# Building a kernel's tables in wide instructions instead of one instruction for each tile and part

## The diff under test

VectorE multiplies the four tiles of a step by their factors in two wide instructions (one for each part, `products`, into an f32 buffer `prod` that lies in `xn`, with room for three steps), ScalarE copies all 1032 columns to f16 in one instruction (`tables_hi`), and VectorE subtracts this from the products in one instruction (`tables_lo`). The products run two steps ahead: those of steps 0 and 1 stand before the first signs, those of step 2 before the first `tables_lo`. In the first superstep ScalarE makes 2 or 3 of a step's four sign tiles (`BUILD_SIGNS`) instead of 1 or 2; step 0 keeps its single tile.

```diff
@@ -67,6 +67,8 @@
     FIRST = 8 + RING
     LEAD = RING - 1
     ACT_SIGNS = (1, 2)
+    BUILD_SIGNS = (2, 3)
+    PRODS = 3
     DIVIDE = 6
     EVICT = 9
     AHEAD = 16 + DIVIDE + RING
@@ -110,6 +112,8 @@
         res = sb("res", [P, 4, F])
         H = sb("H", [P, TILES, F + 3])
         s_col, t_col = H[:, :, S], H[:, :, T_]
+        prod = xn[:].rearrange("p t f -> p (t f)")[:, 0:PRODS * 2 * K * PAD].rearrange(
+            "p (r x k f) -> p r x k f", r=PRODS, x=2, k=K)
         small = sb("small", [P, SMALL])
         W_sb = small[:, 0:F]
         b_col, a_cols, ab_bc = small[:, F:F + 1], small[:, F + 1:F + 3], small[:, F + 3:F + 4]
@@ -180,6 +184,7 @@
         AC_logs = sem("AC_logs")
         AC_ready = sem("AC_ready")
         D_ready = sem("D_ready")
+        prod_ready = sem("prod_ready")
         tables_hi_ready = sem("tables_hi_ready")
         raw_in = [sem(f"raw_in{i}") for i in range(RING)]
         raw_by_pool = [sem(f"raw_by_pool{i}") for i in range(RING)]
@@ -336,14 +341,11 @@
 
             def tables_hi(c):
 
-                for t in range(K * c, K * c + K):
-                    for part in range(2):
-                        last = nc.scalar.activation(BD[:, t, part, 0, :], H[:, t, 0:PAD], ACT.Copy,
-                                                    scale=BD_col[:, part, t:t + 1])
-                last.then_inc(tables_hi_ready, 1)
-
-            act.wait_ge(H_ready, H_GROUPS)
-            act.wait_ge(BD_ready, 1)
+                act.wait_ge(prod_ready, c + 1)
+                nc.scalar.activation(BD[:, K * c:K * c + K, :, 0, :],
+                                     prod[:, c % PRODS].rearrange("p x k f -> p k x f"),
+                                     ACT.Copy).then_inc(tables_hi_ready, 1)
+
             tables_hi(0)
             spread_s(4)
             spread_s(5)
@@ -388,7 +390,7 @@
                         bytes_of(m, r - lag, first=build and r - lag < RING)
                     act.wait_ge(steps_used, 8 * m + (r + 1))
                     act.sem_inc(act_gate, 1)
-                    signs_of(r % 8, r, m + r // 8, ACT_SIGNS[r % 2])
+                    signs_of(r % 8, r, m + r // 8, (BUILD_SIGNS if build else ACT_SIGNS)[r % 2])
                     if build and r < 7:
                         tables_hi(r + 1)
                     if r == EVICT:
@@ -399,9 +401,9 @@
 
                 act.wait_ge(AC_ready, 1)
                 tables_hi(1)
-                signs_of(1, 1, 0, ACT_SIGNS[1])
+                signs_of(1, 1, 0, BUILD_SIGNS[1])
                 bytes_of(0, 0, first=True)
-                signs_of(2, 2, 0, ACT_SIGNS[0])
+                signs_of(2, 2, 0, BUILD_SIGNS[0])
                 tables_hi(2)
                 bytes_of(0, 1, first=True)
                 tables_hi(3)
@@ -602,6 +604,17 @@
             V.scalar_tensor_tensor(out=flag[:, 0:1], in0=glob[:, 2:3], scalar=SPREAD, in1=vec[:, 8:9],
                                    op0=ALU.is_le, op1=ALU.mult).then_inc(flag_ready, 1)
 
+            def products(c):
+
+                for part in range(2):
+                    last = V.tensor_tensor(prod[:, c % PRODS, part], H[:, K * c:K * c + K, 0:PAD],
+                                           BD_col[:, part, K * c:K * c + K].unsqueeze(2).to_broadcast([P, K, PAD]),
+                                           ALU.mult)
+                last.then_inc(prod_ready, 1)
+
+            dve.wait_ge(BD_ready, 1)
+            products(0)
+            products(1)
             signs_of(0, 0, 0, (1, 2, 3)).then_inc(dve_signs, 1)
             dve.wait_ge(*converted(7))
             turn(0, 7)
@@ -615,14 +628,10 @@
 
                 def tables_lo(c):
 
-                    dve.wait_ge(BD_ready, 1)
                     dve.wait_ge(tables_hi_ready, c + 1)
-                    for t in range(K * c, K * c + K):
-                        for part in range(2):
-                            last = V.scalar_tensor_tensor(out=BD[:, t, part, 1, :], in0=H[:, t, 0:PAD],
-                                                          scalar=BD_col[:, part, t:t + 1], in1=BD[:, t, part, 0, :],
-                                                          op0=ALU.mult, op1=ALU.subtract)
-                    last.then_inc(D_ready, 1)
+                    V.tensor_tensor(BD[:, K * c:K * c + K, :, 1, :],
+                                    prod[:, c % PRODS].rearrange("p x k f -> p k x f"),
+                                    BD[:, K * c:K * c + K, :, 0, :], ALU.subtract).then_inc(D_ready, 1)
 
                 def turn_next(m, parity, r):
 
@@ -643,10 +652,14 @@
 
                     c, ss = r % 8, m + r // 8
                     dve.wait_ge(steps_used, 8 * m + (r + 1))
-                    signs_of(c, r, ss, range(ACT_SIGNS[c % 2], K)).then_inc(dve_signs, 1)
+                    signs_of(c, r, ss, range((BUILD_SIGNS if build else ACT_SIGNS)[c % 2], K)).then_inc(dve_signs, 1)
                     if turned and r != EVICT:
                         turn_next(m, parity, r - lag)
                     if build:
+                        if c + 2 < C:
+
+                            dve.wait_ge(D_ready, c)
+                            products(c + 2)
                         tables_lo(c)
                         dve.wait_ge(D_ready, c + 1)
                     if c == 0:
@@ -698,6 +711,7 @@
 
 
                 dve.wait_ge(AC_ready, 1)
+                products(2)
                 tables_lo(0)
                 step(0, 0, 1, build=True, turned=False)
                 turn_next(0, 0, 0)
```

## The program it belongs to

```python
def reference(x, adj, W_w, W_b, a_src, a_dst, a_b):    # x 4096 x 128 f32, adj 4096 x 4096 int32 (0 or 1)
    h = jnp.maximum(_layernorm(x, axis=-1), 0.0)
    H = h @ W_w.T + W_b
    e = (H @ a_src)[:, None] + (H @ a_dst)[None, :] + a_b
    e = jnp.where(adj == 0, -jnp.inf, e)
    e = jnp.where(e >= 0, e, 0.2 * e)
    return x + jax.nn.softmax(e, axis=1) @ H
```

## Baseline

| | before |
|---|---|
| median of 3 runs (lowest to highest) | 328.44 us (326.06 to 331.04) |
| profiled execution: time, span | 326.95 us, 325.2 us |
| busy: TensorE, VectorE, ScalarE, GpSimd | 268.4, 275.1, 236.3, 85.0 us |
| high halves of the tables on ScalarE (64 instructions) | 19.5 us busy |
| low halves of the tables on VectorE (64 instructions) | 17.4 us busy |
| transfers | 71.62 MB, mean 220 GB/s |

### Profiler output for the unedited kernel

The page is one execution under the profiler, slowest core; times in us unless marked ns, Lnnn a source line. Parts: engine busy times, 40 slices in busy tenths (PEclk is TensorE's granted clock), DMA queues, the critical chain, the costliest instruction groups (busy, mean ns, idle before and its releaser), DMA issues. The chain is left out here.

```text
span 325.2 us, 6989 instructions
## 1 busy us (share of the span) xinstructions
PE 268.4 (83%) x2230; PEld 225.7 (69%) x2230; DVE 275.1 (85%) x668; ACT 236.3 (73%) x282; POOL 85.0 (26%) x148
## 2 busy tenths in 40 slices
PE   0725976867678998999999899999998999999950
PEld 0723862756557876888888678887887788888840
DVE  3869783989999879999998899999979999999450
ACT  3063778999997979797997879788879899454020
POOL 0045000112121325143532443243426212002020
PEclk9985995989999999999999999999999999999995
DMA  7999999698898999999999999999999993000101
GB/s 194 246 248 245 240 234 258 169 232 205 208 215 179 239 305 310 309 255 296 309 298 254 299 291 278 255 286 288 287 297 295 303 292 109 13 0 0 32 4 33
DMA packets 23456, 71.62 MB, mean 220 GB/s; under 512 B 4880, under 2 KB 5008, under 8 KB 23440
## 3 DMA queue, kind: packets, MB, share of 16 engines
q1 hardware_dynamic: 15120, 44.19, 51.8%
q0 software_dynamic: 8320, 27.27, 31.0%
HBM read 69.34 MB, written 2.10 MB: 220 GB/s over the span
## 5 line engine op out<-in xcount | busy, mean ns | idle before, releaser
L901 PE MATMUL ps<-BD,hi_mask 128*128 128x258 f16 x1024 | 231.5, 273 | 20.1 <-DVE hi_mask L584 16.7
L903 PE MATMUL ps<-BD,lo_mask 128*128 128x258 f16 x1024 | 231.6, 275 | 0.0
L901 PEld LDWEIGHTS ps<-BD,hi_mask 128*128 128x128 fp8e4 x1024 | 100.7, 98 | 39.5 <-issue 25.6
L368 ACT ACTIVATE adj<-raw 128x2048 fp8e4<-128x2048 int32 x56 | 105.7, 1901 | 16.2 <-DMA raw<-in_adj 15.1
L903 PEld LDWEIGHTS ps<-BD,lo_mask 128*128 128x128 fp8e4 x1024 | 100.1, 98 | 15.1
L795 POOL DMA_DIRECT2D raw<-in_adj x104 | 59.9, 578 | 162.9 <-ACT adj L368 158.8
L324 ACT ACTIVATE lo_mask<-s_bc,H 128x512 int8 (+1 forms) x96 | 77.0, 857 | 8.4 <-PE ps L903 8.3
L573 DVE TENSOR_SCALAR lo_mask<-s_bc,nt_col 128x512 uint8<-128x512 f32 (+1 forms) x160 | 73.2, 523 | 0.0
L581 DVE SCALAR_TENSOR_TENSOR lo_mask<-AT,lo_mask 128x512 uint32<-128x512 uint32 x64 | 45.4, 710 | 10.0 <-ACT lo_mask L324 9.2
L455 DVE STREAM_TRANSPOSE AT<-adj 128x256 uint32<-128x256 uint32 x128 | 48.6, 417 | 4.7 <-ACT adj L368 4.6
L584 DVE SCALAR_TENSOR_TENSOR hi_mask<-AT,lo_mask 128x512 uint32<-128x512 uint32 x64 | 44.6, 696 | 2.2
(11 more groups left out here) (91 smaller groups left out, 106.2 us busy)
## 6 DMA issues: line engine op xcount, KB each, us to landing
raw<-in_adj SPq DMA_DIRECT2D x152, 256.0 KB, 9.0
raw<-in_adj POOLq DMA_DIRECT2D x104, 256.0 KB, 9.6
x_sb<-in_x SPq DMA_DIRECT2D x16, 128.0 KB, 2.9
out<-res SPq DMA_DIRECT2D x32, 64.0 KB, 8.6
small<-in_weights SPq DMA_DIRECT2D x1, 132.5 KB, 2.3
```

What stands on the lines that cost most here:

```text
L368: nc.scalar.activation(adj8[:, r % RING, :], raw[:, r % RING].rearrange("p s j -> p (s j)"), ACT.Sign, saturate=False).then_inc(raw_conver ...
L901: T.matmul(ps[:, g, 0:2 * PAD], his[:, k, P * g:P * g + P], tables[:, K * c + k, 0], start=first, stop=final)
L903: last = T.matmul(ps[:, 4 + g, 0:2 * PAD], los[:, k, P * g:P * g + P], tables[:, K * c + k, 1], start=first, stop=final)
```

## Timing with the edit

Change in run time: -1.5%.

| | before | after |
|---|---|---|
| median (lowest to highest), 20 runs each | 329.00 us (325.44 to 335.15) | 324.62 us (320.06 to 330.32) |
| ratio, 95% interval | | 0.9852 (0.9811 to 0.9893), faster by 1.5% |
| profiled execution, span | 325.2 us | 321.5 us |
| busy over the span: VectorE, ScalarE | 275.1, 236.3 us | 275.0, 230.2 us |

A forecast was written before the change was run, and what follows sets the result against it. The prediction took ScalarE and VectorE, not TensorE, to bound the building steps; masks 4 to 5 us earlier, 4.2 us carried to the end: 328.4 - 4.2 = 324.2 us, 319.5 to 329.0 eight times in ten.

The forecast's parts named there:

- Only the building steps get shorter: First superstep: only its some seven table-building steps can shorten; later TensorE is busy 39.53 of 40 us.
- ScalarE's net relief: ScalarE, each building step: copies from 2.3 to 1.15 us, one more sign tile about 0.75 us; net 0.45 us less.
- VectorE's own work: VectorE, each building step: tables 0.25 us more, one sign tile 0.42 us less; gain 0.2 us.
- the way to a slower kernel that was named: Wide VectorE operations cost 0.5 us more a step, kernel ends at 331 us; slower by over 2% got 0.06.
- Masks of the last building step 4 to 5 us earlier: VectorE, end of building steps: products fill idle time, engines hand over once a step; masks about 4 to 5 us earlier.
- Loads 3 to 4 us earlier: Loads, released by ScalarE's conversions, move up 3 to 4 us.
- Some of it lost afterwards: After the building steps TensorE and transfers are nearly equally full, so some gain is lost; 4.2 us reaches the end.

The follow-up runs named there:

- the 334.33 us one: Changed kernel's VectorE part with ScalarE as in the kernel before (narrow high halves, old split); its traced execution took 334.33 us, median 326.83 us, ratio 0.9958.

## Review

### Why the prediction was right, and which term of it was mis-sized

**The main cause.** One ScalarE copy of 1032 columns in place of eight of 129 takes 1.4 us a step off ScalarE (2.33 us to 0.95 us in its row of work), and this is what makes the kernel 1.5% faster (329.00 to 324.62 us), by two ways. VectorE waits less for ScalarE in the first building steps, and ScalarE can take seven sign tiles from VectorE, which limits the later ones. All of VectorE's part without it (products ahead and subtraction wide, ScalarE as before) left a ratio of 0.9958 (0.9907 to 1.0008), whose interval does not meet that of the whole change, 0.9852 (0.9811 to 0.9893); of the 5.3 us by which the stretch from VectorE's flag instruction, just ahead of the building steps, to the masks of the last building step gets shorter, 3.7 were missing then. And the new split of signs without it made that stretch 3.4 us longer. Over that stretch the change is a sum of three parts, in this order:

- wide copy on ScalarE alone (it reads other data, so no products are made): 48.0 to 44.0 us, kernel ratio 0.9897;
- products and subtraction on VectorE in wide form as well: 44.0 to 44.8 us, ratio 0.9949. VectorE is busy 2.0 us longer and idles 1.2 us less. This part is a cost: the copy can't scale each tile, so somebody has to make the products;
- the new split of signs: 44.8 to 42.7 us, ratio 0.9852.

The sizes depend on this order. With VectorE's part first, that part is worth 1.6 us and the copy behind it another 1.6 (both rough, since the traced execution between them was a long one), because either of them alone removes the same 3.6 us of VectorE's idle time. The new split is worth its 2.1 us only behind the copy.

What makes the copy cheap is not fully separated: it has one instruction where there were eight, and it also no longer scales. At 0.82 ns a column (the slope between the 1055 ns of 1032 columns and the 1892 ns of 2048) the part of an instruction beyond its columns is 389 - 106 = 283 ns for a narrow copy with a scale and 1055 - 850 = 205 ns for the wide one without. So up to 8 x 78 ns = 0.6 us of the 1.4 may be the scale's, an estimate; no run had narrow copies without a scale.

Over that stretch VectorE is busy 39.4 us against 40.5 before; its idle time falls from 7.5 to 3.3 us. So of 5.3 us, 4.2 are waits that are gone and 1.1 is work.

**Only the building steps get shorter: held.** From the last building step's masks to the end of the span the kernel takes 228.6 us before and 229.1 after.

**ScalarE's net relief, forecast 0.45 us a step: right in sign, too small.** The forecast's own terms, 2.3 - 1.15 - 0.75, make 0.40 us. From ScalarE's third conversion on, the conversions of the building steps came 5.22 us apart before and 4.55 us after, 0.67 us less. The copy was put at 1.15 us and is 1055 ns alone and 0.95 us in a full queue; the narrow ones stood at 389 ns and 2.33 us for eight. The Trainium skill ("VectorE: DVE Perf Modes", the section on the TRN2 errata) puts a ScalarE instruction between SBUF tiles at 224 cycles plus one for each column at 1.2 GHz, an estimate of 1047 ns for 1032 columns and 1893 for 2048; the trace agrees with 1055 and 1892 ns. For the narrow copies the measurement decides: by the same row 129 columns would be an estimated 294 ns, and they took 389.

**VectorE's own work, forecast 0.25 us more for the tables and 0.42 us less for a sign tile: held.** The tables take 1.21 + 1.26 us a step against 2.2, and a tile is 0.4 us; over seven steps and the start VectorE is busy 1.1 us less, where 7 x 0.2 = 1.4 us was forecast. The same page and section of the Trainium skill gives an f32 addition of two tensors as (columns + 151) cycles at 0.96 GHz, an estimate of 695 and 1232 ns; the trace has 682 ns for 516 columns with a broadcast operand and 1218 ns for 1032 with strided f16 halves. So the way to a slower kernel that was named, 0.5 us a step more for such operands, did not come.

**Masks of the last building step 4 to 5 us earlier: 5.3 us, just outside.** This is the step that was mis-sized, and its reasons were weighed wrongly. It was put down to products that fill idle time and no longer wait, and to engines that no longer stall on each other's narrow chains. The lead of the products is worth something (one step ahead instead of two: 2.2 us later, all of it idle time, of which 0.4 is only a longer wait for the factors), but filling VectorE's idle time with the narrow work of the first step, and nothing else, moved those masks by 0.2 us and the time not at all (ratio 1.0027). VectorE wide and ahead with ScalarE as before cut its idle time from 7.5 to 3.9 us, but with 2.0 us more of work, and gave 0.9958, with 1 inside the interval. What brought the rest was the copy on ScalarE and the sign tiles that it made room for.

**Loads 3 to 4 us earlier: held, a little more.** The loads follow ScalarE's conversions, and the last conversion of the building steps starts 46.3 us behind the flag before and 42.0 after.

**Some of it lost afterwards: open.** 5.3 us of the stretch from the flag to the last building masks stand against 0.0148 x 329 = 4.9 us of the time (3.5 to 6.2 us). In the traced executions of seven kernels, the 334.33 us one left out, what follows those masks took 228.6 to 231.1 us with no order by what was changed, so half a microsecond of loss can't be told from none. With the change and the old split, 3.2 us of that stretch stand against 1.7 us of the time (0.3 to 3.0). The forecast carried 4.2 us and 324.2 us; 324.62 us came. Part of that closeness is luck: the gain was 4.4 us by the medians and 4.9 by the ratio, and the base of the forecast, 328.44 us from three runs, came out as 329.00 from twenty.

### What to carry to other kernels

Where two engines are both full in a stretch, try on paper what each alone would give: here relief of VectorE alone gave nothing or little, relief of ScalarE alone most (4.0 of 5.3 us, with the multiplication left out), and the new split only paid once the copy had made room for it. Merging eight short instructions saved 1.4 us on ScalarE and cost 0.3 us on VectorE, which did an extra pass for it: look for the saving on the engine where an instruction costs most beyond its columns, and count a scale that goes with the narrow form. When the effect is as small as the scatter between executions, read it from a marker within the trace, between two instructions that bound the changed stretch, and check its start against a second engine: here that moved a result by up to 0.9 us.

### What the runs showed of the hardware

On ScalarE eight Copy instructions of 129 columns, back to back, start (2.43 - 0.39) / 7 = 0.29 us apart, of which the columns, by the slope between 1032 and 2048 columns ((1892 - 1055) / 1016 = 0.82 ns each), are 0.11 us: over 60% of each is fixed, if that slope holds for them (it is taken between two different operations, so this is an estimate). On VectorE eight of 129 start (2.15 - 0.34) / 7 = 0.26 us apart, and four products of 516 columns (2.52 - 0.68) / 3 = 0.61 us apart. By VectorE's slope between 516 and 1032 columns ((1218 - 682) / 516 = 1.04 ns) the columns are 0.13 us of its 0.26. What is left beyond the columns is thus, by these estimates, wider on ScalarE (0.18 us) than on VectorE (0.12 us), and I had not expected that one merged copy would be worth more than everything done to VectorE. A broadcast f32 operand cost VectorE nothing that shows: 682 ns for 516 columns, against 690 ns for 516 columns without one.
